# Selective scan of a Perceiver block: other places for delta*u, the driven products, two logarithms, the inverse buffers and the turns of the terms

### What does this kernel compute?

```python
A = -jnp.exp(A_log)                                   # d x n
x_dbl = x @ W_x                                       # x: the layernorm's output, u of the scan
delta, B, C = x_dbl[..., :64], x_dbl[..., 64:80], x_dbl[..., 80:]
delta = softplus(delta @ W_dt + b_dt)
dA = einsum('bld,dn->bldn', delta, A)
dB_u = einsum('bld,bld,bln->bldn', delta, u, B)
dA_shift = concatenate([dA[:, 1:], zeros_like(dA[:, :1])], axis=1)
dA_cumsum = exp(flip(cumsum(flip(dA_shift, axis=1), axis=1), axis=1))     # the decay w
xs = cumsum(dB_u * dA_cumsum, axis=1) / (dA_cumsum + 1e-12)
y = einsum('bldn,bln->bld', xs, C) + u * D
x = x + (y @ W_out + b_out)
```

### What does the change do?

delta*u is computed by VectorE and written to PSUM bank 5 instead of by GpSimd to SBUF. All four driven products are on VectorE and read it there; before, GpSimd did one and a half of them. The logarithms of chunks 2 and 3 are GpSimd's, so TensorE computes those of chunk 1 alone; `a_rows` and its load grow from two chunks to three, the diagonals shrink from two chunks to one. There are four inverse buffers, and the logarithms no longer wait for terms. The additions of pairs of terms are gone: all sixteen terms are turned one by one by transposing matmuls that add up in one bank, Y = 0, each block of four following the numerators of the next chunk. ScalarE copies rT after the first decays and logarithm instead of before them. VectorE's order is driven 0, terms 0, driven 1, driven 2, terms 1, driven 3, terms 2, terms 3.

```diff
@@ -169,7 +169,7 @@
         aT = sb("aT", [P, DC, NS])
-        a_rows, diag = in_ctx_raw([("a_rows", [P, 2, DC, NCH, P], F32), ("diag", [P, DC, NS - 2 * NCH, P], F32)])
+        a_rows, diag = in_ctx_raw([("a_rows", [P, 3, DC, NCH, P], F32), ("diag", [P, DC, NCH, P], F32)])
         wc = sb("wc", [P, DC, D])
         wout_c = sb("wout_c", [P, DC, D])
         wout_mean = sb("wout_mean", [P, DC])
...
@@ -189,8 +189,7 @@
         driven = in_qk_lo([(f"driven{c}", [P, DC, NCH, P], F32) for c in range(CH)])
         terms = in_wv([(f"terms{c}", [P, NCH, D], F32) for c in (0, 1)]) \
             + in_wo([(f"terms{c}", [P, NCH, D], F32) for c in (2, 3)])
-        inv_w = [inv_w0, inv_w1]
-        parts_of_y = in_probs([(f"part{c}", [P, 2, D], F32) for c in range(CH - 1)])
+        (inv_w2,) = in_probs([("inv2", [P, DC, NCH, P], F32)])
         yT = sb("yT", [P, DC, P])
...
-            (n, [P, 2, P], F32) for n in ("whole0", "whole1", "low_sums0", "low_sums1")])
-        whole, low_sums = sums[:2], sums[2:]
+            (n, [P, 2, P], F32) for n in ("whole0", "whole1", "low_sums0", "low_sums1")] + [("inv3", [P, DC, NCH, P], F32)])
+        whole, low_sums, inv_w3 = sums[:2], sums[2:4], sums[4]
+        inv_w = [inv_w0, inv_w1, inv_w2, inv_w3]
         w0, w2 = in_qk_hi([("w0", [P, DC, F], F32R), ("w2", [P, FC, D], F32R)])
         (w1,) = in_query_weights([("w1", [P, FC, F], F32R)])
         x3 = sb("x3", [P, DC, 2, P], F32R)
...
         VALUES_BANK = [0, 1, 4]
-        NUM_BANK = [4, 5, 6, 2, 3]
+        NUM_BANK = [4, 6, 1, 2, 3]
+        DU, Y = 5, 0
         H1_GROUPS = [(0, 1), (1, 1), (2, 2), (4, 2), (6, 2)]
         H2_GROUPS = [(0, 2), (2, 2), (4, 2), (6, 1), (7, 1)]
...
@@ -313,7 +314,7 @@
             def diagonals(c):
-                pool.tensor_tensor(diag[:, c], spread(ident, 1, NS - 2 * NCH), spread(aT[:, c, NCH:NS - NCH], 2, P), ALU.mult) \
+                pool.tensor_tensor(diag[:, c], spread(ident, 1, NCH), spread(aT[:, c, NCH:2 * NCH], 2, P), ALU.mult) \
                     .then_inc(sig["diag_ready"], 1)
             def second_weights(c):
...
@@ -359,28 +360,14 @@
             pool.wait_ge(sig["tri_in"], 16)
             pool.wait_ge(sig["bc_ready"], 1)
             masked_b(0)
-            pool.wait_ge(sig["delta_ready"], 1)
-            pool.tensor_tensor(du[:], delta[:], xn2[:], ALU.mult).then_inc(sig["du_ready"], 1)
-            for c in range(1, CH):
-                masked_b(c)
+            masked_b(1)
             pool.wait_ge(sig["a_rows_ready"], 1)
             pool.wait_ge(sig["rows_ready"], 1)
-            pool.tensor_tensor(w[CH - 1][:], a_rows[:, 1], spread(r_rows[:].rearrange("p (c d) -> p c d", c=DC), 2, NCH),
-                               ALU.mult).then_inc(sig["last_logs"], 1)
-            pool.wait_ge(sig["du_ready"], 1)
-            du_wide = spread(du[:].rearrange("p (c d) -> p c d", c=DC), 2, NCH)
-            pool.wait_ge(sig["w_ready"], 4)
-            pool.tensor_tensor(driven[2][:, 0], w[2][:, 0], du_wide[:, 0], ALU.mult).then_inc(sig["driven_pool"], 1)
-            pool.wait_ge(sig["w_ready"], 5)
-            pool.tensor_tensor(driven[3][:], w[3][:], du_wide, ALU.mult).then_inc(sig["driven_pool"], 1)
-            for c in range(1, CH - 1):
-                pool.wait_ge(sig["terms_ready"], c + 1)
-                pool.wait_ge(sig["term_ready"], (NCH - 1) * (c + 1))
-                pool.tensor_tensor(parts_of_y[c][:], terms[c][:, 0:2], terms[c][:, 2:4], ALU.add) \
-                    .then_inc(sig["part_pool"], 1)
+            for c in range(2, CH):
+                pool.tensor_tensor(w[c][:], a_rows[:, c - 1], spread(r_rows[:].rearrange("p (c d) -> p c d", c=DC), 2, NCH),
+                                   ALU.mult).then_inc(sig["last_logs"], 1)
+                masked_b(c)
         @block.tensor
         def _(pe):
...
@@ -578,23 +565,16 @@
             for c in range(DC):
                 last = pe.matmul(bank(4, P, c * P), delta[:, c * P:(c + 1) * P], tri_after, start=True, stop=True)
             last.then_inc(sig["r_summed"], 1)
-            def decay_logs(c):
-                if c == 2:
-                    pe.wait_ge(sig["w_ready"], DC)
-                    pe.wait_ge(sig["rows_ready"], 1)
+            def decay_logs():
                 for k in range(DC):
-                    pe.matmul(bank(2 * (c % 2) + k), rT[:, k, :],
-                              diag[:, k, (c - 1) * NCH:c * NCH, :].rearrange("p n d -> p (n d)"),
+                    pe.matmul(bank(2 + k), rT[:, k, :], diag[:, k].rearrange("p n d -> p (n d)"),
                               start=True, stop=True).then_inc(sig["ar_summed"], 1)
             def numerators(c):
                 pe.wait_ge(sig["tri_b_ready"], c + 1)
-                if c < 3:
-                    pe.wait_ge(sig["driven_dve"], c + 1)
-                if c >= 2:
-                    pe.wait_ge(sig["driven_pool"], c - 1)
+                pe.wait_ge(sig["driven"], c + 1)
                 for i in range(2):
                     half = 2 * c + i
                     if half >= len(NUM_BANK):
@@ -611,38 +591,31 @@
             pe.wait_ge(sig["diag_ready"], DC)
             pe.wait_ge(sig["rT_ready"], 1)
-            def turn_and_add(part, end=False):
-                for c in range(DC):
-                    last = pe.matmul(bank(c, P), part[:, c * P:(c + 1) * P], ident, start=False, stop=end)
+            def turn_terms(c):
+                for n in range(NCH):
+                    if n < NCH - 1:
+                        pe.wait_ge(sig["term_ready"], (NCH - 1) * c + n + 1)
+                    else:
+                        pe.wait_ge(sig["terms_ready"], c + 1)
+                    for k in range(DC):
+                        last = pe.matmul(bank(Y, P, k * P), terms[c][:, n, k * P:(k + 1) * P], ident, is_transpose=True,
+                                         start=False, stop=(c == CH - 1 and n == NCH - 1), skip_group_check=True)
                 return last
-            decay_logs(1)
-            decay_logs(2)
+            decay_logs()
+            pe.wait_ge(sig["diag_d_ready"], DC)
+            for c in range(DC):
+                pe.matmul(bank(Y, P, c * P), diag_d[:, c, :], xn2T[:, c, :], start=(c == 0), stop=False,
+                          skip_group_check=True)
             numerators(0)
             numerators(1)
+            turn_terms(0)
             numerators(2)
-            pe.wait_ge(sig["diag_d_ready"], DC)
-            for c in range(DC):
-                pe.matmul(bank(c, P), diag_d[:, c, :], xn2T[:, c, :], start=True, stop=False)
-            pe.wait_ge(sig["part_dve"], 1)
-            for i in range(2):
-                turn_and_add(parts_of_y[0][:, i, :])
+            turn_terms(1)
             numerators(3)
-            pe.wait_ge(sig["part_pool"], 1)
-            for i in range(2):
-                turn_and_add(parts_of_y[1][:, i, :])
-            for n in range(NCH):
-                if n == 2:
-                    pe.wait_ge(sig["part_pool"], 2)
-                    for i in range(2):
-                        turn_and_add(parts_of_y[2][:, i, :])
-                if n < NCH - 1:
-                    pe.wait_ge(sig["term_ready"], (NCH - 1) * (CH - 1) + n + 1)
-                else:
-                    pe.wait_ge(sig["terms_ready"], CH)
-                last = turn_and_add(terms[CH - 1][:, n, :], end=(n == NCH - 1))
+            turn_terms(2)
+            last = turn_terms(CH - 1)
             last.then_inc(sig["y_turned"], 1)
             pe.wait_ge(sig["x1c_ready"], 1)
...
@@ -829,20 +802,18 @@
                     for k in range(DC):
                         act.wait_ge(sig["first_logs"], k + 1)
                         act.activation(w[0][:, k], w[0][:, k], ACT.Exp, scale=-1.0).then_inc(sig["w_ready"], 1)
-                elif c == CH - 1:
-                    act.wait_ge(sig["last_logs"], 1)
+                elif c >= 2:
+                    act.wait_ge(sig["last_logs"], c - 1)
                     act.activation(flat(w[c]), flat(w[c]), ACT.Exp, scale=-1.0).then_inc(sig["w_ready"], 1)
                 else:
-                    act.wait_ge(sig["ar_summed"], 2 * c)
-                    two_banks = ps[:, 2 * (c % 2):2 * (c % 2) + 2, :].rearrange("p c n -> p (c n)")
-                    act.activation(flat(w[c]), two_banks, ACT.Exp, scale=-1.0).then_inc(sig["w_ready"], 1)
+                    act.wait_ge(sig["ar_summed"], DC)
+                    act.activation(flat(w[c]), ps[:, 2:4, :].rearrange("p c n -> p (c n)"), ACT.Exp, scale=-1.0) \
+                        .then_inc(sig["w_ready"], 1)
             def logs(c):
                 act.wait_ge(sig["w_ready"], c + 2)
-                if c >= 2:
-                    act.wait_ge(sig["terms_ready"], c - 1)
-                act.activation(flat(inv_w[c % 2]), flat(w[c]), ACT.Ln, bias=eps[:, 1:2]).then_inc(sig["l_ready"], 1)
+                act.activation(flat(inv_w[c]), flat(w[c]), ACT.Ln, bias=eps[:, 1:2]).then_inc(sig["l_ready"], 1)
             def inverses(c):
```

(49 more changed lines are left out.)

### What does the profiler show before the change?

One profiled execution on the slowest core, in us unless ns is written; L12 is line 12 of the kernel. 1 busy time (PEld: TensorE's weight loads), 2 busy tenths in 40 slices (PEclk: granted clock), 3 DMA queues, 4 the chain that ended last, 5 costly groups with the idle time before them and its releaser, 6 DMA issues.

```text
span 101.4 us, 1811 instructions; the slowest of 8 cores (99.3 to 101.4 us)
## 1 busy us (share of the span) xinstructions
PE 89.4 (88%) x665; PEld 75.2 (74%) x665; DVE 64.9 (64%) x142; ACT 57.2 (56%) x132; POOL 40.5 (40%) x41
## 2 busy tenths in 40 slices
PE   5947899977999599999999999599598999999990
PEld 2226898867999499999797646346387797889980
DVE  1332293987977388978445874589999830586551
ACT  5200436795570999989995012399927802654530
POOL 3000770999993960000000371999991800000000
DMA  2699999999999891000000000000000000000001
GB/s 59 54 344 264 327 303 287 325 372 279 292 334 296 166 256 71 0 6 0 0 0 0 0 0 0 0 0 6 0 0 0 0 0 0 0 6 0 0 0 52
DMA packets 4025, 10.40 MB, mean 102 GB/s; under 512 B 561, under 2 KB 1330, under 8 KB 3506
## 3 DMA queue, kind: packets, MB, share of 16 engines
q1 hardware_dynamic: 4018, 10.30, 33.9%
HBM read 10.17 MB, written 0.13 MB: 102 GB/s over the span
## 4 chain that ended last, share of the span: by engine, by line
PE 65%; DVE 13%; ACT 8%; DMA 6%; issue 4%; SPq 0%; DVEq 0%
PE ps L397 22%; PE ps L677 7%; DMA wq<-in_wq 6%; PE ps L389 5%; PE ps L617 5%; PE ps L390 4%; PE ps L516 4%; PE ps L476 3%; PE ps L435 3%; PE ps L404 2%; DVE driven L1056 2%; PE ps L704 2%; DVE driven L1058 2%; PE ps L608 2%; DVE terms L1065 2%
## 5 line engine op out<-in xcount | busy, mean ns | idle before, releaser
L972 DVE SCALAR_TENSOR_TENSOR zT<-last_probs,rows,ps 128x256 f32<-128x256 f32 x16 | 7.0, 477 | 6.1 <-PE ps L397 6.1
L347 POOL TENSOR_SCALAR w<-w_raw,sign 128x2048 fp32r<-128x2048 f32 x1 | 2.0, 1970 | 20.4 <-DVE w_raw L990 20.4
L737 ACT ACTIVATE ps<-ps,neg_max 128x257 f32<-128x257 f32 x16 | 7.3, 456 | 3.4 <-DVE neg_max L946 3.4
L397 PE MATMUL ps<-pT_hi,ctx_hi 128*128 128x256 f32 x32 | 6.8, 293 | 2.7 <-DVE pT_lo L962 1.4
L404 PE MATMUL ps<-idle 128*128 128x512 bf16 x25 | 8.0, 465 | 1.2 <-DVE idle L896 1.2
L608 PE MATMUL ps<-driven,tri_b 128*128 128x256 f32 x32 | 7.5, 381 | 1.1 <-DVE driven L1056 1.1
L677 PE MATMUL ps<-h,w 128*128 128x256 f32 x64 | 8.2, 284 | 0.1
L729 ACT CAST qk_hi<-ps 128x512 fp32r<-128x512 f32 x8 | 4.2, 597 | 6.9 <-PE ps L435 6.9
L677 PEld LDWEIGHTS ps<-h,w 128*128 128x128 f32 x64 | 7.8, 188 | 0.5 <-DVE h L1101 0.3
L608 PEld LDWEIGHTS ps<-driven,tri_b 128*128 128x128 f32 x32 | 5.9, 190 | 2.7 <-issue 1.8
L758 ACT ACTIVATE w<-k,sign 128x1024 fp32r<-128x1024 uint8 x5 | 6.3, 1266 | 2.4 <-DMA k<-in_k 2.4
(11 more groups left out here) (156 smaller groups left out, 244.8 us busy)
## 6 DMA issues: line engine op xcount, KB each, us to landing
ctxT_raw<-in_ctxT SPq DMA_DIRECT2D x4, 258.0 KB, 10.0
wq<-in_wq SPq DMA_DIRECT2D x2, 512.0 KB, 7.3
wkT<-in_wk SPq DMA_DIRECT2D x2, 512.0 KB, 8.4
ctx_raw<-in_ctx SPq DMA_DIRECT2D x4, 256.0 KB, 10.7
wv<-in_wv SPq DMA_DIRECT2D x1, 1024.0 KB, 14.8
wo<-in_wo SPq DMA_DIRECT2D x1, 1024.0 KB, 16.8
k<-in_k SPq DMA_DIRECT2D x1, 1024.0 KB, 18.7
a_rows<-in_a_rows SPq DMA_DIRECT2D x1, 1024.0 KB, 13.9
```

The lines of the kernel that those rows point to most:

```text
L397: last = pe.matmul(dst, lhs[i](k), rhs[j](k), start=(n == 0), stop=(n == 5))
L737: last = act.activation(exps, exps, ACT.Exp, bias=neg_max[:, u % PB, gi:gi + 1], accum_out=row_sum[:, u % PB, gi:gi + 1])
L972: last = dve.scalar_tensor_tensor(zT[:, c, half * H // 2:(half + 1) * H // 2, b * L:(b + 1) * L], last_probs[u % 2][:].rearrange("p (h q) ...
```

### What were the times without the change?

| | |
|---|---|
| time, median of 3 runs | 103.97 us (103.0 to 104.42) |
| profiled execution's own time | 103.39 us |
| its span, slowest core (0); all cores | 101.4 us; 99.3 to 101.4 us |
| granted TensorE clock, core 0 | 1.000 |
| busy over the span | PE 89.4, PEld 75.2, DVE 64.9, ACT 57.2, POOL 40.5 us |
| stretch 64 to 84 us, the scan: busy of 20 us | PE 17.70, PEld 13.79, DVE 16.07, ACT 13.04, POOL 14.74 us |

### What was predicted before the run?

Nothing saturated; the path passes between VectorE, ScalarE and TensorE. 74.7 + 5.4 + 2.0 = 82.1, with last terms (0.8) and turns (0.4) 83.3 against 83.84: a gain of 0.5 us, so 103.4 us, 102.2 to 104.9.

### What happened to the run time?

New time over old: 1.027, so slower.

The change made the kernel slower: 106.81 us, median of 4 runs (106.11 to 115.24), against 103.83 us (103.0 to 104.42); the ratio is 1.027, 95% interval 1.0158 to 1.0382, which leaves open whether the loss is over 2%. The forecast was 103.4 us, 102.2 to 104.9.

What follows compares the result with a forecast made beforehand.

Steps and rivals of the forecast that it cites:

- a driven product: VectorE's product with one operand in PSUM, beside GpSimd, between delta and yT: about 1.3 us each.
- the decay logs would start 5.0 us behind the start of delta: On TensorE, rT's copy following the first logarithm (ends 68.22): start near 68.7 us instead of 65.98.
- half of the 3.67 us: TensorE's decay logs, ending near 70.5 us: half of the earlier 3.67 us.
- the term of 1.8 us that was mis-sized: TensorE's decay logs in the predicted path, from near 68.7 to near 70.5 us.
- Its sum of the rest: Path behind the decay logs: from 70.5 us through skip term, numerators, terms, driven product 1 and turns to 83.3.
- three chunks of numerators, turns and last terms: TensorE without a gap from 74.7: numerators 5.4 us, turns 2.0; then last terms 0.8, last turns 0.4.
- Its strongest way to the other side: VectorE and GpSimd still disturb each other: three driven products cost 0.7 us more each, time 105.6 us; no separate chance.

### Why was the prediction wrong?

The main cause of the loss is where ScalarE copies rT. The change put that copy behind the first decays and logarithm; TensorE then had nothing to do for 3.4 us, its clock was halved, and it began the decay logs 2.9 us later than before at half speed. The stretch from delta to the copy of yT took 21.8 to 23.7 us instead of 20.1. Moving only the copy back made the changed kernel 102.29 us, ratio 0.9895 to the kernel before, in place of 1.027; moving only that copy in the kernel before, to the late place, made that one 107.02 us, ratio 1.0384. (delta is the scan's step size, rT holds its sums over the tokens, and from them TensorE makes the decay logs, the logarithms of the decays; yT is the scan's turned output.)

Point by point:

- The prediction said that a driven product (VectorE's w*delta*u for one chunk) with one operand in PSUM would take 1.3 us beside GpSimd, read from a neighbouring instruction with such an operand. Right: 1.22 us for the one that met GpSimd's logarithm, against 1.9 and 3.2 for the two that met GpSimd's work before; the other three took 1.2 with GpSimd idle. In a kernel with rT's copy early and the clock held, moving delta*u back to SBUF and nothing else made that product 3.13 us and the stretch from delta to yT 2.1 us longer.
- It said that the decay logs would start 5.0 us behind the start of delta, for rT's copy would follow the first logarithm. Right: 5.11 us, against 2.2 before. The extra 0.15 us fits VectorE's product delta*u, which the sum left out: it took 1.22 us, and VectorE's logarithms of chunk 0, which stand behind it, started 0.24 us later than before (1.59 instead of 1.35 us behind the start of delta).
- It said that the decay logs would take half of the 3.67 us that two chunks had taken before. This is the step that failed: the term of 1.8 us that was mis-sized. They took 3.41 us on the slowest core, at a granted clock of 0.50, and the prediction says nothing of the clock, which was 1.00 through the scan on every core before. TensorE's last work ahead of the hole ended 1.7 us behind the start of delta, before and after alike, so the hole of 3.3 us could be read from its own sum; it didn't ask what a TensorE without work for that long would do. On the whole stretch the half clock cost 1.5 to 3.3 us by core, 2.2 in the mean, against the same kernel with the hole filled.
- Its sum of the rest was short by 0.8 us: with the hole filled by idle matmuls and the clock held, delta to yT took 20.4 us where the prediction had 19.6 (83.3 against a start of delta at 63.74). Half of that is lost before the numerators of chunk 1 (11.4 us behind the start of delta instead of 11.0) and half behind, where three chunks of numerators, turns and last terms took 9.0 us instead of 8.6. Even at the full clock, then, the change would have been no gain in this stretch: 20.4 against 20.1.
- Its strongest way to the other side was a disturbance between VectorE and GpSimd that stayed, at 0.7 us for each of three products (by its own 1.9 and 1.3 it is 0.6). It didn't come. Its sum of 2.1 us agrees by luck with what delta*u in SBUF cost in the stretch: there a single product lost 1.9 us, and not three of them 0.7 each. The time was missed by the clock instead: with the hole filled the ratio is 1.0137 (1.0032 to 1.0242) instead of 1.027 (1.0158 to 1.0382).

The account of the stretch from delta to yT, on cores whose clock was held in it: 20.14 us before; 18.13 with the change and rT first; 20.37 with the change as it was made, its hole filled. So the moved products, the four inverse buffers and the single turns together bring 2.0 us, the late copy costs 2.2 us, and the half clock 1.5 to 3.3 us on top (21.84 to 23.65 us). With rT first but delta*u in SBUF the stretch took 20.19 us, as before the change: without delta*u in PSUM the rest of the change brings nothing here. What each of the inverse buffers, the turns and the two logarithms on GpSimd brings by itself was not tried.

### What carries over to other kernels?

When a change puts anything ahead of the instruction that feeds TensorE, work out the hole that it leaves there, not only the delay: here a hole of 3.4 us was followed by half clock on every core, in all four executions. One of 2.2 us was followed by it on five cores of eight with rT copied early, and on one of eight with rT late and the first hole filled, so these traces give no safe length. A clock of 1.00 in the trace before holds only for the holes of that trace. Where the hole can't be avoided, matmuls whose results nobody reads can hold the clock, and in both runs that had them they delayed nothing. The instruction that another engine waits for (here a copy of 0.37 us) goes ahead of longer work on its own engine where that work can wait.

### What was not expected of the hardware?

- Half clock came with different length and effect on the cores of one execution, 3.4 us on some and 6.8 us on others, though the hole was 3.4 us on all; delta to yT differed by 1.8 us between cores (21.8 to 23.7 us). The clock fell 1.1 to 4.4 us behind the start of the hole: on the four cores with 6.8 us early, at 1.1 to 1.7 us, and on core 5 last, when TensorE was at work again.
- With rT copied first, a hole of 2.2 us was enough on five cores and not on three; with 9 idle matmuls (8 records, 2.10 us) in it, no core of the profiled execution lost the clock.
- An output in PSUM didn't spare VectorE the delay: delta*u, with both inputs in SBUF, took 1.22 us for 256 elements when written to PSUM and 1.21 when written to SBUF, and ended 0.3 us behind GpSimd's masked B both times. Delta itself, of the same size but with an operand in PSUM, took 0.42 us beside the same masked B. That it waited for GpSimd is read from these times; no run took GpSimd's work away.
